# Products of ones on TensorE in the first 17 microseconds of a fused two-layer kernel

**Trace summary.** How to read it: one execution, slowest core, us unless ns; L and a number is a source line. 1 busy time by engine, 2 the same in 40 slices (tenths; PEclk the granted TensorE clock), 3 DMA queues, 4 the chain that set the end, 5 groups by cost and what they waited for, 6 DMA issues and landing times.

```text
span 160.2 us, 2203 instructions; the slowest of 8 cores (157.9 to 160.2 us)
## 1 busy us (share of the span) xinstructions
PE 137.0 (85%) x808; PEld 105.9 (66%) x808; DVE 87.6 (55%) x196; ACT 66.9 (42%) x139; POOL 62.9 (39%) x69
## 2 busy tenths in 40 slices
PE   0164899999999999969899988769798999999992
PEld 0153668777658747857678545549477779998780
DVE  0002120865739413988966789997957355920531
ACT  3034005354874759902692241861680142303010
POOL 4000301906699972041079437574000059640200
PEclk9999999999999999999999999996999999999999
DMA  4999999722246774000007431265000002000011
GB/s 111 268 272 307 352 321 333 258 106 40 91 139 168 223 197 151 2 2 0 0 4 217 126 115 40 81 186 200 0 4 0 0 2 70 0 0 0 0 65 65
DMA packets 6266, 18.09 MB, mean 113 GB/s; under 512 B 496, under 2 KB 752, under 8 KB 6128
## 3 DMA queue, kind: packets, MB, share of 16 engines
q1 hardware_dynamic: 5968, 15.69, 31.8%
q10 hardware_dynamic: 288, 2.27, 4.9%
HBM read 17.43 MB, written 0.52 MB: 112 GB/s over the span
## 4 chain that ended last, share of the span: by engine, by line
PE 54%; DVE 14%; POOL 9%; issue 8%; DMA 8%; ACT 6%; DVEq 0%; ACTq 0%; POOLq 0%
PE psum L166 9%; PE psum L168 9%; PE psum L167 9%; POOL w_low L357 7%; DMA ternary<-in_pack 4%; DMA stage<-in_down 3%; PE psum L943 3%; PE psum L934 2%; PE psum L865 2%; PE psum L919 2%; PE psum L915 2%; PE psum L969 2%; ACT arena L397 2%; DVE inverse_sums L682 1%; PE psum L955 1%
## 5 line engine op out<-in xcount | busy, mean ns | idle before, releaser
L357 POOL TENSOR_TENSOR w_low<-stage,w_high 128x512 fp32r<-128x512 f32 (+2 forms) x42 | 49.4, 1201 | 27.9 <-ACT w_high L397 27.8
L397 ACT ACTIVATE w_high<-stage 128x512 fp32r<-128x512 f32 (+2 forms) x42 | 23.2, 593 | 7.7 <-DMA stage<-in_g 2.7
L166 PE MATMUL psum<-w_high,h_split 128*128 128x448 f32 (+2 forms) x56 | 21.6, 386 | 0.0
L168 PE MATMUL psum<-w_high,h_split 128*128 128x448 f32 (+2 forms) x56 | 20.3, 363 | 0.0
L167 PE MATMUL psum<-w_low,h_split 128*128 128x448 f32 (+2 forms) x56 | 20.3, 362 | 0.0
L397 ACT ACTIVATE arena<-psum 128x512 f32<-128x512 f32 (+3 forms) x22 | 11.2, 516 | 20.8 <-PE psum L904 6.5
L391 POOL TENSOR_TENSOR arena<-arena,choice 128x448 f32<-128x448 f32 x4 | 3.7, 935 | 29.6 <-DVE choice L824 20.0
L166 PE MATMUL psum<-w_high,inner_split 128*128 128x512 f32 x30 | 11.9, 396 | 0.0
L166 PEld LDWEIGHTS psum<-w_high,h_split 128*128 128x128 f32 x56 | 10.6, 188 | 1.8 <-issue 0.7
L168 PE MATMUL psum<-w_high,inner_split 128*128 128x512 f32 x30 | 11.8, 392 | 0.0
L167 PE MATMUL psum<-w_low,inner_split 128*128 128x512 f32 x30 | 11.7, 391 | 0.0
(11 more groups left out here) (205 smaller groups left out, 284.0 us busy)
## 6 DMA issues: line engine op xcount, KB each, us to landing
bit_stage<-in_bits SPq DMA_DIRECT2D x1, 2560.0 KB, 26.4
stage<-in_up SPq DMA_DIRECT2D x4, 512.0 KB, 17.7
stage<-in_down SPq DMA_DIRECT2D x4, 512.0 KB, 4.2
stage<-in_g SPq DMA_DIRECT2D x4, 448.0 KB, 4.0
stage<-in_u SPq DMA_DIRECT2D x4, 448.0 KB, 3.5
tables<-in_pack ACTq DMA_DIRECT2D x1, 1718.0 KB, 14.5
stage<-in_d SPq DMA_DIRECT2D x3, 512.0 KB, 3.5
tables<-in_pack SPq DMA_DIRECT2D x1, 566.0 KB, 27.0
```

Source lines behind the costliest of these rows:

```text
L166: pe.matmul(out, lhs[0], rhs[0], start=start, stop=False)
L168: return pe.matmul(out, lhs[1], rhs[0], start=False, stop=stop)
L357: g.tensor_tensor(low, src, f32(high), ALU.subtract).then_inc(w_low, 1)
L397: copy = lambda dst, src, **k: a.activation(dst, src, ACT.Copy, **k)
```

**Timings so far.**

| what | value |
|---|---|
| time, median of 3 (lowest to highest) | 161.7 us (161.32 to 162.24) |
| profiled execution, its own time | 161.99 us |
| span of its slowest core, 5 | 160.2 us |
| spans of the eight cores | 157.9 to 160.2 us |
| core 2 | 160.1 us |
| TensorE busy, whole span | 137.0 us, 85% |
| first product (L865) on core 5 | 7.51 us |
| TensorE busy, 8 to 16 us, in stretches of 2 us | 1.26, 1.33, 0.16, 1.64 us |
| TensorE busy, 18 to 40 us | all of it |
| granted TensorE clock, 0 to 40 us | 1.00 |
| idle of TensorE before L865 (second), L870, L876, L882, L915, core 5 | 0.74, 0.67, 1.84, 0.36, 0.66 us |
| DMA share, 4 to 24 us | 0.87 to 1.09 |
| issue and median time to landing of `x` | 1.17 us, 14.8 us |
| the same of `pack3` | 1.18 us, 14.5 us |
| the same of `expert` | 2.15 us, 16.4 us |

**Computes.**

```python
h = gelu(embedding @ W0 + b0); h = gelu(h @ W1 + b1)
att = softmax(h @ W2 + b2)                       # 8 shares for each sample
agg_w = einsum('bk,koi->boi', att, weight); agg_b = att @ bias_k
cond(x) = einsum('boi,bih->boh', agg_w, x) + agg_b

x = x + L0_attn(cond_L0(x))
x = x + L0_ffn(cond2_L0(x))                      # grouped convolution + context, then FFN, layer norm
x = x + L1_attn(cond_L1(x))                      # 8-bit activations, ternary weights, 32 heads
x = x + L1_ffn(cond2_L1(x))                      # 16 experts, top 2
```

**Change tried.**

`ones` is filled first on GpSimd. TensorE gets a function `keep` that issues products of ones into bank 7 of PSUM, whose result nothing reads; it is called after the wait for `ones` with 18 products and then at five places of the chain, with 4, 4, 8, 2 and 5.

```diff
+        g.memset(f32(ones[:, :]), 1.0).then_inc(S["filled"], 1)
         g.memset(ones32[:, :], 1.0).then_inc(S["filled"], 1)
         g.memset(ident[:, :], 0.0).then_inc(S["filled"], 1)
-        g.memset(f32(ones[:, :]), 1.0)
...
-        pool.wait_ge(S["filled"], 2)
+        pool.wait_ge(S["filled"], 3)
...
-        act.wait_ge(S["filled"], 1)
+        act.wait_ge(S["filled"], 2)
         a.activation(warm[:, :], ones32[:, 0:1], ACT.Gelu)
...
+        def keep(products):
+
+            for _ in range(products):
+                mm(psum[:, 7, :], ones[:, 0:P], ones[:, :], start=True, stop=True)
+
+        pe.wait_ge(S["filled"], 1)
+        keep(18)
         pe.wait_ge(S["p1_in"], 16)
         for layer, w in ((0, w0), (1, w1)):
             if layer:
+                keep(4)
                 pe.wait_ge(S["gelu"], 1)
...
+        keep(4)
         pe.wait_ge(S["gelu"], 2)
...
+        keep(8)
         pe.wait_ge(S["shared"], 1)
...
+        keep(2)
         pe.wait_ge(S["p2_in"], 16)
         pe.wait_ge(S["attT_out"], 1)
...
+        keep(5)
         pe.wait_ge(S["shares_out"], 1)
         pe.wait_ge(S["ctx_out"], 1)
```

**After the run.** The kernel now needs 5.8% more time.

The change makes the kernel slower: 170.94 us, median of 4 runs (170.47 to 171.93), against 161.68 us before (161.32 to 162.24, 4 runs). The ratio is 1.0577, 95% interval 1.0521 to 1.0633, that is 9.3 us. Some executions of these kernels are lengthened by a lower granted clock on some cores (here one of 163.2 us with 128 rows of ones, 166.58 and 171.66 us with fewer products), and comparisons leave these out.

The account below looks back on a forecast made before the run. Up to about 23 us, TensorE and the chain of small products and activations bound core 5. Gains of 2.8 to 3.8 us, up to 0.7 us more, less about 0.6 us, gave 159.0 us, range 157.4 to 161.0 us.

Parts of the forecast that it names:

- the slow stretch before 23 us: Core 5 up to about 23 us: TensorE bound, L915 at 1.89 us against 1.01 us later, the ratio of its two clock levels.
- the added products raise the clock, half of the eighteen at each level: First group of added products: half run at each clock level, together 6.8 us, ending near 8.1 us.
- the quick spell behind unbroken work: Later rows of the profile before: quick product groups follow unbroken TensorE work, L915 taking 1.01 us.
- six in 1.66 us: Six products of this kind in a row in a later stage, used to estimate 0.25 us each.
- The price of a product: Each added product: 0.25 us estimated at the upper clock level, twice that at the lower.
- The overruns: Groups of 4, 4, 8, 2 and 5 products: fill their waits and overrun them by some 0.1 to 0.6 us each.
- The strongest way to the other side: Clock stays low before real work, eighteen end near 10.3 us, later groups overrun at twice length: 165 us; slower 0.08.
- The gain, had the clock risen,: From L915 on: 2.8 to 3.8 us over L915, L919 and L943, up to 0.7 us more from core 5's earlier start.
- the first part: Ahead of L915: gain largely hidden, since that stage also waits for x, landed at about 16.0 us on core 5.
- the forecast took 0.6 us off: Later path: about 0.6 us of gain not passed on, since loads of weights do not all come earlier.

**Why the prediction was wrong.**

The main cause of the 9.3 us: the added products fill 64 of the array's 128 rows, and here such products did not bring TensorE to its upper level. After 8.05 us of them without a pause the next products still ran at half pace (1.45 us for the first layer), so the 41 added products cost 0.43 us each, in place of the 0.25 us for which the groups behind the first eighteen were sized, and overran every wait of the serial chain. With 128 rows in place of 64 and nothing else changed the kernel took 159.40 us against 162.54 us of the kernel before; the same 128 rows with half of them zero gave 159.13 us against 161.41 us; 64 rows of another type gave 170.88 us, and 64 rows of changing data 171.07 us.

Point by point:

- **That the slow stretch before 23 us is TensorE at its lower level** (`kernels.0` and `latw.0` take nearly twice the time of their later use) **was right.** With 128 rows of ones ahead of it the products of the first layer took 0.73 to 0.84 us in place of 1.45 us, `kernels.0` took 2.0 us in place of 3.8 us and `latw.0` 1.99 us in place of 2.84 to 3.78 us. The Trainium skill says the same in "TensorE: Matmul & The Clock Gate", section "The HAM clock gate": half rate is the default state and activity releases it; the products of 128 rows agree, the next point tells of those that do not. The prediction has the granted clock full throughout, but the page before shows one slice near 110 us at 6 tenths, and at 108 to 110 us the row reads 0.50.
- **That the added products raise the clock, half of the eighteen at each level, was the step that failed.** The prediction took the quick spell behind unbroken work as sign that any unbroken work would do, and did not weigh that the work ahead of that spell was products of 128 rows, while the added ones have 64. The eighteen took 8.05 us on each core instead of the 6.8 us that were forecast. Nor did the quick pace of the same 64-row products later in the kernel (six in 1.66 us) show that they could raise the clock: there it was already up. The Trainium skill says in "TensorE: Matmul & The Clock Gate", section "The HAM clock gate", that the gate is set by how busy the engine has been recently. Here TensorE was busy for 8.05 us without a pause and stayed at its lower level, so the measurement decides.
- **The price of a product** was estimated as 0.25 us at the upper and 0.5 us at the lower level; it measured 0.24 us (128 rows, between a group of four and one of eight) and 0.43 us. The overruns were forecast as 0.1 to 0.6 us per group; at the lower level they were 0.7 to 1.8 us, and with the 1.8 us of the first eighteen they sum to 8.5 us of the 9.0 us by which the spans differ.
- **The strongest way to the other side** was named rightly, that the clock does not rise before the real work, but sized at 165 us. Its end of the eighteen, 10.3 us, was too late by a microsecond; what it allowed for the groups behind them was too little, and no sum was given for it. 18 products of 0.43 us plus 23 more are 17.6 us, and the gaps that they could have filled (7.51 us less the start at 1.3 us, and 4.3 us in the chain) are 10.5 us; with the drain of the last product of each group the difference is more than 7 us, which puts the time near 169 us.
- **The gain, had the clock risen,** was sized rightly: 159.0 us was forecast, 2.7 us less than before, and 128 rows of ones gave 159.40 us (3.1 us less than the kernel before beside it), 128 rows half zero 159.13 us (2.3 us less). On core 5 `kernels.0` started at 16.5 us with 128 rows of ones, hardly sooner than the 16.75 us of before, and the gain came behind it, as forecast: the first `mix0` began at 20.8 us in place of 23.2 us. The reason given for the first part did not hold, though: `x` had landed at 15.9 us, and `kernels.0` followed the last group of added products without a pause, so it was these that held it. Behind it the load of `expert`, which landed at 18.8 us, held `latw.0` for 0.40 us, which is of the kind and size for which the forecast took 0.6 us off.

More throttling later or slower transfers are not the main cause: the mean granted clocks are 0.986 to 1.000 after as they were 0.989 to 1.000 before, and with 14, 1, 1, 4, 0 and 1 products of 64 rows `kernels.0` started at 17.20 us, against 25.22 us with the full counts, and the kernel took 163.04 and 163.44 us against 162.54 us of the kernel before, so that of the 9.3 us some 0.9 us at most by these two runs can have another source.

**What to carry to other kernels.**

Give filler that is to bring TensorE to its upper level all 128 rows: 128 rows raised it here and 64 did not, and counts between them were not run. Zeros in the unused half were enough, and cost one memset. See in the trace that the clock did rise, by the time of one and the same product before and behind the filler, and size filler for a serial chain so that it still fits its waits if it does not. Products that have only been seen running fast in the middle of other work have not been shown to raise the clock.

**What the runs showed of the hardware.**

- Products of 64 rows end to end for 8 us, in fp32r or f32, with constant or changing data, left the clock at its lower level; eighteen 128-row products with the same columns raised it before they ended (5.75 to 6.93 us in all, against 8.04 or 8.05 us) on each of the eight cores.
- The values play no part that shows: 64 rows of zeros beside 64 rows of ones raised it as 128 rows of ones did.
- The column of the granted clock in the profile of before reads 1.00 throughout the first 40 us, although L915 takes 1.89 us at 16.75 us and 1.01 us at 30.76 us. The low start of TensorE had to be read from durations. Later the column does follow: at 108 to 110 us it reads 0.50, and the eight products of L969 take 1.92 us there, 1.16 us at 95.26 us.
- Whether 64-row products can hold the clock up, once it is up, no run here shows. The kernel before has 17 of them between 89.1 and 100.5 us, where the clock reads 1.00, but products of 128 rows stand between them.
